# A two-layer decoder block: causal attention computed in 32-row and 32-column pieces, and one set of loads moved into a later block of code

## The chip, the cores and the metric

The kernel runs on one core of one Trainium2 chip. A core has five engines that run beside each other and wait for one another through semaphores: TensorE (PE in the profile; PEld is its loading of weights), VectorE (DVE), ScalarE (ACT), GpSimd (POOL) and SyncE (SP, which here only issues DMAs). The metric is the device time of one execution in microseconds, lower is better.

## The reference

Six sublayers, each of the form x = x + f(layernorm(x)), act on x of 16 batches x 128 tokens x 256 channels in float32: linear attention, cross-attention, a ternary feed-forward, causal attention, a second cross-attention, and a feed-forward of 16 routed experts and a shared one. The causal attention is the one that changes:

```python
Q, K, V = (proj_split(w, b) for w, b in ((q_w, q_b), (k_w, k_b), (v_w, v_b)))   # 16 heads of 16 channels
S = jnp.einsum('hid,hjd->hij', K, Q) * SCALE                                     # SCALE = 16 ** -0.5
decay = jnp.where(delta < 0, 0.0, -delta.astype(jnp.float32) ** ALPHA)           # delta = i - j, ALPHA = 1
S = jnp.where(delta < 0, -jnp.inf, S) + decay
C = jax.nn.softmax(S, axis=-1)
attn = jnp.einsum('hij,hjd->hid', C, V)
return attn @ o_w.T + o_b
```

## The kernel before

The program is a row of blocks of code, one for each sublayer (stage1 to stage6) with a preparing block ahead (stage0) and a storing one behind. Between two blocks all engines meet: no engine starts the next block before every engine, SyncE with its DMA issues too, has come to the end of this one. x stays in SBUF as 16 blocks of 128 rows (one for each batch), and each sublayer leaves the next layernorm, transposed, in hT. Weights lie in two arenas, used in turn.

stage0 loads x, computes the first layernorm and transposes it. Its SyncE list issues the loads of x, of the linear attention's weights (`load_weights(sync, 1)`), and then the weights of the cross-attention (`load_weights(sync, 2)`, six DMAs into arena_even) and three small router tables. In stage1, the linear attention, SyncE has nothing to do. The weights of set 2 are first waited for in stage2.

stage4, the causal attention, is a software pipeline over the 16 blocks of rows. Each engine has a list of steps, written out by hand as `body(i, on)`; `pipeline` runs it with a hardware loop for the middle of the 19 rounds. Each step waits for semaphores and signals one when it is done. For one block of rows:

- `stage_h` (ACT) copies the block's hT; `project_qk` (PE) makes q and k transposed (8 matmuls); `add_bias` (ACT, four activations of 128x128) stores them.
- POOL builds qm: q of each head, with the other heads' rows zeroed by a mask (two tensor operations of 128x1024).
- `scores` (PE, line 1576): for each quad q of four heads one matmul of kT (128 rows) with 512 columns of qm, into one of two banks in turn. Float32 matmuls stand in the profile as two loads of weights and two matmuls each.
- `decayed` (DVE) adds the decay and causal mask while copying to SBUF; `maxima`, `negate` (DVE); `exps` (ACT, 16 activations of 128x128 a block).
- `transpose_p` (PE) transposes the four heads' weights into one bank, `copy_pT` (DVE) stores them; `weigh` (PE, line 1593): for each head the transposed weights are loaded as the stationary operand, and v with a column of ones (17 columns) goes past.
- `invert`, `divide` (DVE), `transpose_ao` (PE), `copy_aoT` (ACT), `project_y` (PE, 2 matmuls), `add_y` (DVE, into x), and the layernorm of the new x: `norm_stats` (DVE), `norm_rstd` (POOL), `norm_apply` (DVE), `norm_transpose` (PE), `norm_store` (ACT).

A round of the pipeline holds the scores of block i, the weighing of block i - 1, the output of block i - 2 and the layernorm of block i - 3.

Of the kernel before, what the change touches and what calls it, by code (L numbers as in the profile page):

```python
# [49 lines left out]
def build_decoder(nc, A, out, stages=6):  # L50
    with ExitStack() as top:
# [54 lines left out]
        def clear_semaphores(pool, stage):  # L106
            for used in stage_sems[stage]:
# [43 lines left out]
        wo4 = c4(KD * D, "p (k n) -> p k n", k=KD)  # L151
        qk4_bias = c4(4)
# [3 lines left out]
        head_rows = c4(P // HD)  # L156
        loads4 = [(wqk4, A["wqk4"].rearrange("(k p) n -> p k n", p=P)), (wv4, A["wv4"].rearrange("(k p) n -> p k n", p=P)),
                  (wo4, A["wo4"].rearrange("(k p) n -> p k n", p=P)), (qk4_bias, A["qk4_bias"]), (v4_bias, A["v4_bias"]),
                  (o4_bias, A["o4_bias"]), (decay4, A["decay4"]), (head_rows, A["head_rows"])]
# [144 lines left out]
        def stage0(c, blocks):  # L304
# [89 lines left out]
        def stage1(c, blocks):  # L394
# [291 lines left out]
            @block.sync  # L686
            def _(sync):
                pass
# [381 lines left out]
        def stage3(c, blocks):  # L1070
# [11 lines left out]
            spare_at = even_at + 4 * 2720  # L1082
# [266 lines left out]
        def stage4(c, blocks):  # L1349

            sem = sem_maker(4, c)
            s = NormSems(sem)
            w = carver(work)
            HT = P // HD
            VW = HD + 1
            qb = w(KD * P, "p (j t) -> p j t", j=KD)
            kT = w(KD * P, "p (j t) -> p j t", j=KD)
            qm = w(H * P, "p (h t) -> p h t", h=H)
            vx = w(H * VW, "p (h e) -> p h e", h=H)
            sm = w(H * P, "p (h t) -> p h t", h=H)  # L1360
            prob = w(H * P, "p (h t) -> p h t", h=H)
            probT = w(H * P, "p (h t) -> p h t", h=H)
            ao = w(D)
            aoT = w(D, "p (j t) -> p j t", j=KD)
            mx = w(H)
            nmx = w(H)
            rz = w(H)
            b_qk, b_v, b_S, b_pT, b_small, b_pv, b_y = bank[0], bank[1], (2, 3), 4, bank[5], bank[6], bank[7]
            copied, qk_ps, qk_sb, q_mask, v_ps, v_sb = sem("hTs"), sem("qk"), sem("qk_sb"), sem("q_mask"), sem("v"), sem("v_sb")
            S_ps, S_decayed, S_max, S_neg, S_exp = sem("S"), sem("S_decayed"), sem("S_max"), sem("S_neg"), sem("S_exp")  # L1370
            pT_ps, pT_sb, pv, z_inv, ao_sb = sem("pT"), sem("pT_sb"), sem("pv"), sem("z_inv"), sem("ao")
            aoT_ps, aoT_sb, y_ps = sem("aoT"), sem("aoT_sb"), sem("y")
            setup, x_bias = sem("setup"), sem("x_bias")
            quad = lambda q: slice(QUAD * q, QUAD * q + QUAD)
            block = blocks.enter_context(nc.Block())

# [5 lines left out]
            def _(act):  # L1382
                wait_weights(act, 4)

                def stage_h(n):
                    act.wait_ge(qk_ps, n)
                    act.wait_ge(v_ps, n)
                    nc.scalar.activation(hTs[:, :, :], hT[:, :, ds(n * P, P)], ACT.Copy).then_inc(copied, 1)

                def exps(n, q):  # L1390
                    wait_past(act, pT_ps, NQ * n + q - 3)
                    act.wait_ge(S_neg, NQ * n + q + 1)
                    for h in range(QUAD):
                        g = QUAD * q + h
                        a = nc.scalar.activation(prob[:, g, :], sm[:, g, :], ACT.Exp, bias=nmx[:, g:g + 1], scale=HD ** -0.5)  # L1395
                    a.then_inc(S_exp, 1)

                def add_bias(n):
                    act.wait_ge(qk_ps, n + 1)
                    act.wait_ge(S_ps, NQ * n)  # L1400
                    act.wait_ge(q_mask, 2 * n)
                    for j in range(2 * KD):
                        dst = qb[:, j, :] if j < KD else kT[:, j - KD, :]
                        a = nc.scalar.activation(dst, b_qk[:, j * P:j * P + P], ACT.Identity, bias=qk4_bias[:, j:j + 1])  # L1404
                    a.then_inc(qk_sb, 1)

                def copy_aoT(n):
                    act.wait_ge(aoT_ps, n + 1)
                    act.wait_ge(y_ps, n)
                    nc.scalar.activation(aoT, b_small[:, 0:D].rearrange("p (j t) -> p j t", j=KD), ACT.Copy).then_inc(aoT_sb, 1)  # L1410

                def body(i, on):
                    if on[0]:
                        stage_h(i)
                    if on[0]:
                        add_bias(i)
                    if on[1]:
                        exps(i - 1, 3)
                    if on[3]:
                        norm_store(act, s, i - 3, b_small)  # L1420
                    if on[2]:
                        copy_aoT(i - 2)
                    if on[0]:
                        exps(i, 0)
                    if on[0]:
                        exps(i, 1)
                    if on[0]:
                        exps(i, 2)
                pipeline(act, 3, body)

            @block.gpsimd
            def _(pool):
                clear_semaphores(pool, 3)
                wait_weights(pool, 4)

                def body(i, on):
                    if on[3]:
                        norm_rstd(pool, s, i - 3)
                    if on[0]:
                        pool.wait_ge(qk_sb, i + 1)  # L1440
                        pool.wait_ge(S_ps, NQ * i)
                        for j in range(KD):
# [1019 lines left out]
```

## Time and profile before

| what | time |
|---|---|
| median of 3 runs | 1563.07 us (1562.5 to 1563.2) |
| the profiled execution, by the clock of the runs | 1562.88 us |
| its span, from the first to the last instruction | 1561.1 us |
| stage4 in it, from 747.2 to 989.8 us | 242.6 us |

The profile is of one execution. Busy times of engines overlap; an engine that is always busy may set the pace, but what counts is which wait ends last at a given place. "Mean ns" of a matmul counts from its start to its modelled end; several are under way at once, so the distance from one start to the next is what a matmul costs in a row of them. The granted clock is TensorE's: 1.00 is 2.4 GHz, 0.50 is 1.2 GHz.

### The profile page before, as it was taken

What the parts mean: (1) busy time and instruction counts of PE and PEld (TensorE: products, weight loads), DVE (VectorE), ACT (ScalarE), POOL (GpSimd) and SP (SyncE); (2) the same over time, 40 slices, a digit from 0 to 9 for tenths busy, and PEclk for the clock granted to TensorE, in tenths of its full rate; (3) what the DMA queues carried; (4) which work ended last, traced back from release to release, by engine and by line L of the source; (5) the groups of instructions that cost most, each with busy time, mean ns of one, the idle gap of its engine ahead of it and who ended that gap; (6) DMA issues with size and microseconds to landing.
All of it is one profiled execution on the core that took longest, in us unless ns stands there. A gap on an engine that the chain in (4) does not pass through costs nothing. (4 is left out here: it accounts for less than half of the span.)

```text
span 1561.1 us, 27098 instructions
## 1 busy us (share of the span) xinstructions
PE 1398.2 (90%) x7494; PEld 1108.2 (71%) x7494; DVE 1022.9 (66%) x3423; ACT 746.8 (48%) x2170; POOL 612.2 (39%) x592
## 2 busy tenths in 40 slices
PE   3887899999999999799799999799999999886793
PEld 1565677777777776688577777578888888674682
DVE  4786678788787886678577777444545455453354
ACT  3333565656566664564445544455555545320230
POOL 3342566566666664254233332021212122207353
PEclk9999999999999999899899999799999999978896
DMA  7002000000000000100400000560000000002455
GB/s 266 1 0 85 3 8 4 5 5 3 5 5 3 5 5 3 36 1 1 136 1 0 0 0 0 159 226 1 14 1 15 1 1 1 1 1 95 132 164 207
DMA packets 55455, 62.46 MB, mean 40 GB/s; under 512 B 4560, under 2 KB 50768, under 8 KB 54864
## 3 DMA queue, kind: packets, MB, share of 16 engines
q1 hardware_dynamic: 51536, 50.95, 10.0%
q0 software_dynamic: 3840, 10.56, 1.9%
q8 instruction: 38, 0.62, 0.2%
q14 instruction: 41, 0.34, 0.1%
HBM read 48.84 MB, written 19.04 MB: 43 GB/s over the span
## 5 line engine op out<-in xcount | busy, mean ns | idle before, releaser
L909 DVE CUSTOM_DVE_ANT_0 work<-work 128x128 f32<-128x128 f32 x512 | 133.1, 313 | 57.6 <-ACT work L852 46.1
L1947 POOL TENSOR_TENSOR arena_odd<-arena_odd,work 128x512 f32<-128x512 f32 x64 | 66.5, 1039 | 246.0 <-DVE work L1902 246.0
L1832 ACT ACTIVATE arena_odd<-arena_odd,work 128x128 f32<-128x128 f32 x256 | 99.6, 390 | 117.9 <-DVE work L1893 117.9
L870 ACT ACTIVATE work<-bank,work 128x128 f32<-128x128 f32 x256 | 113.7, 454 | 54.1 <-DVE work L949 54.1
L250 POOL TENSOR_TENSOR rstd<-var,neg_half 128x1 f32<-128x1 f32 x64 | 37.5, 586 | 217.4 <-DVE var L239 217.4
L1779 PE MATMUL bank<-work,arena_odd 128*128 128x256 f32 x512 | 121.2, 379 | 1.4 <-ACT arena_odd L1839 1.4
L818 PE MATMUL bank<-work 128*128 128x256 f32 x512 | 121.2, 380 | 0.7 <-ACT work L877 0.7
L777 PE MATMUL bank<-ident,work 128*128 128x128 f32 x768 | 105.7, 273 | 10.6 <-POOL work L1051 6.8
L1779 PEld LDWEIGHTS bank<-work,arena_odd 128*128 128x128 f32 x512 | 96.3, 189 | 17.4 <-ACT arena_odd L1839 2.7
L1746 PE MATMUL bank<-h_parts,fold_qk_parts 128*128 128x512 f32 x384 | 104.0, 407 | 3.9 <-DVE h_parts L1877 3.9
L771 PE MATMUL bank<-wq_high_and_h 128*128 128x512 f32 x256 | 105.3, 492 | 0.0
L777 PEld LDWEIGHTS bank<-ident,work 128*128 128x128 f32 x768 | 87.6, 141 | 23.1 <-issue 19.7
L1887 DVE TENSOR_TENSOR arena_odd<-bank,arena_odd 128x512 f32<-128x512 f32 x64 | 44.2, 691 | 90.5 <-PE bank L1755 90.5
L1046 POOL TENSOR_TENSOR work<-work,neg_half 128x4 f32<-128x4 f32 x64 | 67.5, 1054 | 86.7 <-DVE work L921 86.7
L818 PEld LDWEIGHTS bank<-work 128*128 128x128 f32 x512 | 92.3, 190 | 11.5 <-ACT work L877 1.6
L1041 POOL TENSOR_TENSOR work<-work 128x512 f32<-128x512 f32 x64 | 66.6, 1040 | 83.5 <-DVE work L955 83.5
L1395 ACT ACTIVATE work<-work 128x128 f32<-128x128 f32 x256 | 80.1, 394 | 32.6 <-DVE work L1473 31.9
L1755 PEld LDWEIGHTS bank<-work,arena_odd 128*128 128x128 f32 x512 | 67.0, 191 | 31.6 <-issue 30.0
L1056 POOL TENSOR_TENSOR work<-work,neg_half 128x4 f32<-128x4 f32 x64 | 73.8, 1154 | 19.8 <-DVE work L932 19.6
L1746 PEld LDWEIGHTS bank<-h_parts,fold_qk_parts 128*128 128x128 f32 x384 | 67.6, 189 | 16.5 <-issue 2.9
L863 ACT ACTIVATE work<-bank,arena_even 128x512 f32<-128x512 f32 x64 | 44.0, 687 | 68.2 <-PE bank L777 68.2
L1443 POOL TENSOR_TENSOR work<-work,arena_even 128x1024 f32<-128x1024 f32 x32 | 60.2, 1901 | 40.7 <-ACT work L1404 40.7
(286 smaller groups left out, 3583.9 us busy)
## 6 DMA issues: line engine op xcount, KB each, us to landing
h_rows<-in_pad_rows SPq DMA_DIRECT2D x1, 6240.0 KB, 25.4
work<-h_rows SPq DMA_DIRECT2D x12, 520.0 KB, 3.8
x_resid<-in_x SPq DMA_DIRECT2D x4, 512.0 KB, 5.5
arena_even<-in_L_xattn_Wq SPq DMA_DIRECT2D x1, 2048.0 KB, 11.9
arena_even<-in_L_xattn_Wo SPq DMA_DIRECT2D x1, 2048.0 KB, 19.5
arena_odd<-in_L_ffn_w_gate_up SPq DMA_DIRECT2D x1, 2048.0 KB, 8.5
arena_odd<-in_wqT SPq DMA_DIRECT2D x1, 2048.0 KB, 7.9
arena_odd<-in_L_xattn_Wo SPq DMA_DIRECT2D x1, 2048.0 KB, 11.4
```

Source lines behind the costliest of these rows:

```text
L771: m = nc.tensor.matmul(bank[b_q][:, :], hp[:, part, k, :], wt[:, k, q * T4:(q + 1) * T4], start=(j == 0), stop=(j == len(terms) - 1))
L777: t = nc.tensor.transpose(bank[ps][:, h * P:h * P + P], src[:, h, :], ident[:, :])
L818: m = nc.tensor.matmul(b_y[:, 0:D], oT[:, q % 2, h, :], fold[:, QUAD * q + h, :], start=(q == 0 and h == 0), stop=(q == NQ - 1 and h == QU ...
L870: a = nc.scalar.activation(prob[:, q % 2, h, :], bank[b_S][:, h * P:h * P + P], ACT.Exp, bias=nmx[:, g:g + 1], scale=rq[:, g:g + 1], accum ...
L909: t = nc.vector.tensor_tensor_reduce(junk[:, h, :], v, v, 1.0, 0.0, ALU.mult, ALU.add, ssq[:, QUAD * q + h:QUAD * q + h + 1])
L1046: nc.gpsimd.tensor_tensor(rk[:, quad(q)], msq_k[:, quad(q)], neg_half[:, 0:QUAD], ALU.pow).then_inc(k_r, 1)
L1056: nc.gpsimd.tensor_tensor(rq[:, quad(q)], msq_q[:, quad(q)], neg_half[:, 0:QUAD], ALU.pow).then_inc(q_r, 1)
L1395: a = nc.scalar.activation(prob[:, g, :], sm[:, g, :], ACT.Exp, bias=nmx[:, g:g + 1], scale=HD ** -0.5)
L1746: m = nc.tensor.matmul(b_proj[p % 2][:, :], wt[:, k, p % 16, :], hp[:, part, k, :], start=(j == 0), stop=(j == len(terms) - 1))
L1755: m = nc.tensor.matmul(bank[b_S][:, h * P:h * P + P], qT[:, u // 4 % 2, h, b * P:b * P + P], ctxT[:, g % 2, b, :], start=True, stop=True)
L1779: m = nc.tensor.matmul(b_y[b // 2][:, b % 2 * D:b % 2 * D + D], oT[:, h, :], fold[:, QUAD * q + h, :], start=(opens and h == 0), stop=(clo ...
L1832: a = nc.scalar.activation(prob[:, u % 4, h, :], prob[:, u % 4, h, :], ACT.Exp, bias=nmx[:, u % 4, h:h + 1], accum_out=z[:, u % 4, h:h + 1])
```

## The change

Two things are changed.

First, `load_weights(sync, 2)` and the router tables' loads go from stage0's SyncE list to stage1's, which was empty. Ahead of the first two fences: the SyncE list around the end of stage0, before and after (L2392 and L2366 are the branches at the end of a block, L686 and L683 that at the start of stage1).

```order
L195 DMA arena_odd<-in_ln_b 128x256
L195 DMA arena_odd<-in_head_block 128x128
L195 DMA arena_even<-in_L_xattn_Wq 128x2x2048
L195 DMA arena_even<-in_L_xattn_Wk 128x2048
L195 DMA arena_even<-in_wvT 128x16x128
L195 DMA arena_even<-in_L_xattn_Wo 128x16x256
L195 DMA arena_even<-in_gq 128x1
L195 DMA arena_even<-in_gk 128x1
L332 DMA centroids<-in_centroids 128x32
L332 DMA gate_bias<-in_gate_bias 128x16
L332 DMA rank<-in_rank 128x16
L2392 UNCONDITIONAL_BRANCH
```

```order
L196 DMA arena_odd<-in_ln_b 128x256
L196 DMA arena_odd<-in_head_block 128x128
L2366 UNCONDITIONAL_BRANCH
L683 UNCONDITIONAL_BRANCH
L196 DMA arena_even<-in_L_xattn_Wq 128x2x2048
L196 DMA arena_even<-in_L_xattn_Wk 128x2048
L196 DMA arena_even<-in_wvT 128x16x128
L196 DMA arena_even<-in_L_xattn_Wo 128x16x256
L196 DMA arena_even<-in_gq 128x1
L196 DMA arena_even<-in_gk 128x1
L688 DMA centroids<-in_centroids 128x32
L688 DMA gate_bias<-in_gate_bias 128x16
```

Nine DMA issues have moved from ahead of the meeting of all engines at the end of stage0 to behind it.

Second, stage4 is written anew. The decay and mask are put into the score banks by TensorE itself (a matmul of an identity with a table of 512 columns, in the float32r format), and the scores are added to them: for quad q only the 32 rows of k from 32q on are used, two heads side by side at a time, and the four quads have a bank each. q is stored twice, each time with one head of a pair zeroed, by six activations instead of four and POOL's two; the softmax is normalised ahead of the transposes (`sums` and `invert` on DVE, `scale_p` on POOL); two of the four copies of transposed weights go to ACT. In `weigh`, v (16 columns and 16 zeros) is the stationary operand and the transposed weights go past; the four heads of a quad write to the four groups of 32 partitions of one bank, and the result is already transposed, so that `divide` and `transpose_ao` fall away. `project_y` takes four matmuls with a wo4 that has zero rows. The hardware loop is gone: all 20 rounds are written out. Below, TensorE's list around the scores of one block, before and after (banks by number; in the first, L1583 is `transpose_p`, L1600 `transpose_ao`, L1569 `project_v`, L1607 `project_y`; in the second, L1570 is `transpose_p`, L1579 `weigh`, L1589 `project_y`, L1556 the decay).

```order
L1593 MATMUL bank6<-work 128x17 x4
L1583 MATMUL bank4<-ident,work 128x128 x4
L1576 MATMUL bank2<-work 128x512
L1600 MATMUL bank5<-ident,work 128x128 x2
L1576 MATMUL bank3<-work 128x512
L1576 MATMUL bank2<-work 128x512
L1576 MATMUL bank3<-work 128x512
L1569 MATMUL bank1<-arena_even,hTs 128x256 x2
L1583 MATMUL bank4<-ident,work 128x128 x4
L1593 MATMUL bank6<-work 128x17 x8
L1607 MATMUL bank7<-arena_even,work 128x256 x2
```

```order
L1589 MATMUL bank1<-arena_even,work 128x256 x4
L1570 MATMUL bank6<-ident,work 128x128 x4
L1579 MATMUL bank7<-work 32x128 x4
L1556 MATMUL bank2<-decay_parts_5220 128x512
L1556 MATMUL bank3<-decay_parts_5220 128x512
L1556 MATMUL bank4<-decay_parts_5220 128x512
L1556 MATMUL bank5<-decay_parts_5220 128x512
L1561 MATMUL bank2<-work 128x256
L1561 MATMUL bank3<-work 128x256
L1561 MATMUL bank4<-work 128x256
L1561 MATMUL bank5<-work 128x256
```

Four matmuls of 512 columns, two banks in turn, have become four of float32r and eight of 256 columns over four banks (the last four L1561 stand once more behind them), and the weighing of 17 columns a head one of 128 columns into 32 partitions.

The core of the diff (stage4's removed lines stand in the listing above; of added lines those on names and shapes are cut):

```diff
             load_weights(sync, 1)
-            load_weights(sync, 2)
-            for dst, src in ((cent[:, :, :], A["centroids"].rearrange("p (k e) -> p k e", k=KD)),
-                             (gate_bias[:, :], A["gate_bias"]), (rank[:, :], A["rank"])):
-                sync.dma_start(dst, src).then_inc(router_in, 16)
...
         def _(sync):
-            pass
+            load_weights(sync, 2)
+            for dst, src in ((cent[:, :, :], A["centroids"].rearrange("p (k e) -> p k e", k=KD)),
+                             (gate_bias[:, :], A["gate_bias"]), (rank[:, :], A["rank"])):
+                sync.dma_start(dst, src).then_inc(router_in, 16)
...
+    RG = 32
+    b_qk, b_v, b_S, b_pT, b_oT = bank[0], bank[1], bank[2:6], 6, bank[7]
+    b_h, b_y = b_qk[:, 0:D], b_v[:, D:2 * D]
+    def pT_stored(eng, n, q):
+        wait_past(eng, pT_act if q % 2 else pT_dve, 2 * n + q // 2 + 1)
...
     def _(act):
...
         def exps(n, q):
+            wait_past(act, pT_ps, NQ * (n - 2) + q + 1)
             act.wait_ge(S_neg, NQ * n + q + 1)
...
+                a = nc.scalar.activation(prob[:, n % 2, g, :], b_S[q][:, h * P:h * P + P], ACT.Exp, bias=nmx[:, g:g + 1])
         def add_bias(n):
...
+            for j in range(KD):
+                nc.scalar.activation(kT[:, j, :], b_qk[:, (KD + j) * P:(KD + j + 1) * P], ACT.Identity, bias=k4_bias[:, j:j + 1])
+                for side in range(2):
+                    a = nc.scalar.activation(qm[:, j, side, :], b_qk[:, j * P:j * P + P], ACT.Identity,
+                                             bias=q_bias[:, 2 * j + side:2 * j + side + 1], scale=head_side[:, side:side + 1])
+        def copy_oT(n):
+            act.wait_ge(o_ps, NQ * n + NQ)
+            wait_past(act, y_ps, n)
+            nc.scalar.activation(oT, b_oT[:, :].rearrange("p (q t) -> p q t", q=NQ), ACT.Copy).then_inc(oT_sb, 1)
...
     def _(pool):
...
+        def scale_p(n, q):
+            pool.wait_ge(z_inv, 2 * n + q // 2 + 1)
+            v = prob[:, n % 2, quad(q), :]
+            nc.gpsimd.tensor_tensor(v, v, rz[:, quad(q)].unsqueeze(2).to_broadcast([P, QUAD, P]), ALU.mult).then_inc(scaled, 1)
...
     def _(dve):
...
+        def maxima(n, q):
+            dve.wait_ge(S_ps, NQ * n + q + 1)
+            nc.vector.tensor_reduce(nmx[:, quad(q)], b_S[q][:, :].rearrange("p (h t) -> p h t", h=QUAD), AX_X, ALU.max,
+                                    negate=True).then_inc(S_neg, 1)
+        def sums(n, q):
+            dve.wait_ge(S_exp, NQ * n + q + 1)
+            nc.vector.tensor_reduce(z[:, quad(q)], prob[:, n % 2, quad(q), :], AX_X, ALU.add).then_inc(z_sum, 1)
...
     def _(pe):
...
+        def scores(n):
+            pe.wait_ge(setup, 3)
+            for q in range(NQ):
+                wait_past(pe, S_exp, NQ * (n - 1) + q + 1)
+                nc.tensor.matmul(b_S[q][:, :], ident_r, decay_r, start=True, stop=False)
+            pe.wait_ge(qk_sb, n + 1)
+            for j in range(KD):
+                for q in range(NQ):
+                    rows = slice(q * RG, q * RG + RG)
+                    m = nc.tensor.matmul(b_S[q][:, 2 * j * P:2 * (j + 1) * P], kT[rows, j, :],
+                                         qm[rows, j, :, :].rearrange("p s t -> p (s t)"), start=False, stop=(j == KD - 1))
...
         def weigh(n, q):
...
+            pT_stored(pe, n, q)
             for h in range(QUAD):
+                m = nc.tensor.matmul(b_oT[h * RG:h * RG + RG, q * P:q * P + P],
+                                     vx[:, n % 2, h // 2 * (H // 2) + 2 * q + h % 2, :], probT[:, QUAD * q + h, :], start=True, stop=True)
...
         def project_y(n):
...
+            for q in range(NQ):
+                m = nc.tensor.matmul(b_y, oT[:, q, :], wo4[:, q, :], start=(q == 0), stop=(q == NQ - 1))
```

The new lists, each engine's steps of a round i in order:

- PE: scores(i), weigh(i - 2, 3), norm_transpose(i - 3), transpose_p(i - 1, 0), project_v(i), transpose_p(i - 1, 1), weigh(i - 1, 0), project_qk(i + 1), transpose_p(i - 1, 2), weigh(i - 1, 1), project_y(i - 2), transpose_p(i - 1, 3), weigh(i - 1, 2)
- ACT: copy_oT(i - 2), norm_store(i - 3), exps(i, 0), exps(i, 1), copy_pT(i - 1, 1), exps(i, 2), exps(i, 3), add_bias(i + 1), copy_pT(i - 1, 3)
- DVE: maxima(i, 0), copy_pT(i - 1, 0), maxima(i, 1 to 3), copy_v(i), sums(i, 0), sums(i, 1), invert(i, 0), copy_pT(i - 1, 2), sums(i, 2), sums(i, 3), invert(i, 1), add_y(i - 2), norm_stats(i - 2), norm_apply(i - 2)
- POOL: scale_p(i, 0), scale_p(i, 1), norm_rstd(i - 2), scale_p(i, 2), scale_p(i, 3)

## Rows read from the trace of the kernel before

**Rows 1.** The page's head.

```profile
span 1561.1 us, 27098 instructions
```

**Rows 2.** Stretches of the span: the first row names the columns.

```profile
core 0: us, PE busy (x) PEld busy (x) DVE busy (x) ACT busy (x) POOL busy (x), PEclk, DMA share, GB/s
20.20:27.20 7.00, 0.00 (x0) 0.00 (x0) 0.00 (x0) 0.02 (x1) 0.00 (x0) 1.00 1.03 379
747.20:789.95 42.75, 36.11 (x190) 26.26 (x191) 29.13 (x57) 19.91 (x62) 11.25 (x6) 0.91 0.37 124
789.95:953.25 163.30, 159.52 (x1010) 124.22 (x1009) 128.51 (x313) 85.12 (x276) 51.67 (x36) 1.00 0.00 0
953.25:989.80 36.55, 27.50 (x147) 21.47 (x146) 18.27 (x53) 9.98 (x31) 5.91 (x6) 0.73 0.00 0
```

**Rows 3.** Order of time, stage0 to stage1: start us, us, engine, line, operation.

```profile
6.94 0.56 SPq L195 DMA_DIRECT2D arena_odd<-in_head_block  x1
...
10.07 11.75 SPq L195 DMA_DIRECT2D arena_even<-in_L_xattn_Wo  x1
...
19.43 0.69 DVE L319 COPY hT<-bank 128x512 f32<-128x512 f32 x1 [1.75 <-PE bank L380]
...
26.33 0.43 SPq L332 DMA_DIRECT2D rank<-in_rank  x1
27.18 0.42 ACT L433 ACTIVATE hTs<-hT 128x256 f32<-128x256 f32 x1 [8.05 <-PEq L2392]
```

**Rows 4.** DMA issues by line: KB each, median us to landing.

```profile
arena_odd<-in_head_block SPq DMA_DIRECT2D x1, 64.0 KB, 7.6
```

**Rows 5.** Groups between 789.95 and 953.25: xcount | busy us, mean ns | idle, releasers.

```profile
L1576 PE MATMUL bank<-work 128*128 128x512 f32 x96 | 49.6, 618 | 2.8 <-DVE work L1461 1.8
...
L1478 DVE COPY work<-bank 128x512 f32<-128x512 f32 x48 | 33.1, 689 | 21.7 <-PE bank L1583 21.7
...
L1467 DVE TENSOR_REDUCE work<-work 128x4 f32<-128x512 f32 x48 | 32.8, 683 | 0.4
L1583 PE MATMUL bank<-ident,work 128*128 128x128 f32 x192 | 29.2, 275 | 1.0
```

**Rows 6.** Groups of the whole span, of other stages.

```profile
L1041 POOL TENSOR_TENSOR work<-work 128x512 f32<-128x512 f32 x64 | 66.6, 1040 | 83.5 <-DVE work L955 83.5
...
L1218 ACT ACTIVATE work<-bank 128x512 f32<-128x512 f32 x32 | 19.1, 597 | 32.1 <-PE bank L1307 32.1
```

**Rows 7.** Order of time, one round of stage4.

```profile
857.70 1.97 PEld L1562 LDWEIGHTS bank<-hTs,arena_even 128*128 128x128 f32 x16
...
859.58 0.47 PEld L1583 LDWEIGHTS bank<-ident,work 128*128 128x128 f32 x4
...
860.02 0.97 PEld L1593 LDWEIGHTS bank<-work 128*128 128x128 f32 x8
860.05 1.14 ACT L1404 ACTIVATE work<-bank,arena_even 128x128 f32<-128x128 f32 x4 [2.93 <-PE bank L1562]
...
866.66 3.77 ACT L1395 ACTIVATE work<-work 128x128 f32<-128x128 f32 x12 [1.52 <-DVE work L1473]
...
867.57 1.03 PE L1569 MATMUL bank<-arena_even,hTs 128*128 128x256 f32 x4
868.43 0.60 PE L1583 MATMUL bank<-ident,work 128*128 128x128 f32 x4
```

**Rows 8.** Order of time, stage3: float32r matmuls of 512 columns, and what follows.

```profile
713.08 1.70 PEld L1307 LDWEIGHTS bank<-parts,w_ternary 128*128 128x128 f32 x8
...
714.81 1.13 PEld L1319 LDWEIGHTS bank<-w_ternary,parts 128*128 128x128 f32 x8
```

**Rows 9.** Order of time, the start and the end of stage4.

```profile
747.92 3.75 PE L1562 MATMUL bank<-hTs,arena_even 128*128 128x128 f32 x16 [1.66 <-ACT hTs L1388]
...
985.59 0.42 DVE L1483 TENSOR_TENSOR x_resid<-x_resid,bank 128x256 f32<-128x256 f32 x1 [4.68 <-PE bank L1607]
...
989.13 0.38 ACT L268 ACTIVATE hT<-bank 128x256 f32<-128x256 f32 x1 [5.77 <-PE bank L263]
```

More of the change, by code:

```diff
@@ L1368, in stage4 @@
[L1368 to L1372, printed above, removed]
+            oT = w(NQ * P, "p (q t) -> p q t", q=NQ)
@@ L1419, in body @@
+                act.wait_ge(setup, 4)
+                add_bias(0)
+                def body(i, on):
+                    if on[2]:
+                        copy_oT(i - 2)
                     if on[3]:
-                        norm_store(act, s, i - 3, b_small)
-                    if on[2]:
-                        copy_aoT(i - 2)
+                        norm_store(act, s, i - 3, b_h)
                     if on[0]:
                         exps(i, 0)
-                    if on[0]:
                         exps(i, 1)
+                    if on[1]:
+                        copy_pT(i - 1, 1)
@@ L1427, in body @@
                     if on[0]:
                         exps(i, 2)
-                pipeline(act, 3, body)
+                        exps(i, 3)
+                    if i + 1 < NB:
+                        add_bias(i + 1)
+                    if on[1]:
+                        copy_pT(i - 1, 3)
+                bodies(body)
             @block.gpsimd
@@ L1508, in body @@
                     if on[1]:
[L1509 to L1521 removed]
+                        copy_pT(i - 1, 0)
@@ L1522, in body @@
+                    if on[0]:
+                        for q in range(1, NQ):
+                            maxima(i, q)
+                        copy_v(i)
+                        sums(i, 0)
+                        sums(i, 1)
+                        invert(i, 0)
                     if on[1]:
                         copy_pT(i - 1, 2)
-                    if on[1]:
-                        copy_pT(i - 1, 3)
                     if on[0]:
-                        decayed(i, 0)
-                    if on[0]:
-                        maxima(i, 0)
@@ L1546, in body @@
-                    if on[0]:
-                        copy_pT(i, 0)
-                    if on[0]:
-                        maxima(i, 3)
-                pipeline(dve, 3, body)
+                        sums(i, 2)
+                        sums(i, 3)
+                        invert(i, 1)
+                    if on[2]:
+                        add_y(i - 2)
+                        norm_stats(dve, s, i - 2)
+                        norm_apply(dve, s, i - 2)
+                    if i == 0:
+                        for g in range(NG):
+                            xg = x[:, QUAD * g:QUAD * g + QUAD, :]
+                            nc.vector.tensor_tensor(xg, xg, o4_bias.unsqueeze(1).to_broadcast([P, QUAD, D]), ALU.add).then_inc(x_bias, 1)
@@ L1588, in weigh @@
                         pe.wait_ge(v_sb, n + 1)
[L1589 to L1590 removed]
+                        wait_past(pe, oT_sb, n)
+                    pT_stored(pe, n, q)
                     for h in range(QUAD):
[L1592 to L1601 removed]
@@ L1611, in body @@
                     if on[0]:
-                        project_qk(i)
+                        scores(i)
+                    if on[2]:
+                        weigh(i - 2, 3)
+                    if on[3]:
+                        wait_past(pe, s.hT, i - 3)
+                        pe.wait_ge(qk_sb, min(i + 1, NB))
+                        norm_transpose(pe, s, i - 3, b_h)
+                    if on[1]:
+                        transpose_p(i - 1, 0)
+                    if on[0]:
+                        project_v(i)
@@ L1640, in body @@
[L1640 to L1646 removed]
+                        weigh(i - 1, 2)
+                bodies(body)
         def stage5(c, blocks):
@@ L2419, in layout @@
     blocks = lambda v: np.ascontiguousarray(np.reshape(v, (2, P)).T)
+    side = t[:, None] // HD % 2 == np.arange(2)[None, :]
+    wo4 = np.zeros((NQ, QUAD, 32, D), np.float32)
+    for head, rows_of in enumerate(np.reshape(a["L1_attn_o_w"].T, (H, HD, D))):
+        wo4[head % 8 // 2, head // 8 * 2 + head % 2, 0:HD] = rows_of
     below = t[:, None] >= t[None, :]
```

251 lines of the change are left out of this document (80 added, 171 removed).

## The prediction

> **What bounds the kernel now.** I read the stretches first, then the order of time at the two places the change touches, then the groups of stage4's steady part. At the start, no engine does anything between 20.2 and 27.2 us while DMAs run [rows 2]: DVE has stored the last of hT at 20.12, but SyncE is still issuing the cross-attention's weights (one issue alone holds it for 11.75 us) and its last router table at 26.33 to 26.76; ACT starts stage1 at 27.18, 0.42 later [rows 3]. So SyncE's list bounds there, not data: the last DMA that stage1 needs was issued at 6.94 and takes about 7.6 us to land [rows 3, 4].
>
> In stage4's steady part 12 blocks take 163.30 us, 13.61 each, and TensorE is busy for 159.52 of it at the full clock (1.00, its 2.4 GHz level), DVE for 128.51 and ACT for 85.12 [rows 2]. TensorE is the bound. Its largest idle item is small, 2.8 us in 12 blocks, while DVE and ACT wait for it [rows 5].
>
> **The loads' move.** Nine DMA issues leave the end of stage0. With 20.12 as the last end and 0.42 for the meeting, stage1 starts at 20.54 instead of 27.18: 6.6 us less. What hides them then is stage1, whose SyncE list was empty; nobody waits for them before stage2. If SyncE is held by full queues again, that now stands beside stage1's work. The gain is 0 if the weights of set 1 land only at 27; the rows say about 15. I take 6.6.
>
> **Stage4, TensorE per block.** I use the distance from one start to the next [rows 7]. Projection of q and k: 1.88 (857.70 to 859.58). Four transposes: 0.44, so 1.76 for four quads. Two transposes of the layernorm: 0.22. v: 0.86 (867.57 to 868.43), so 0.215 for a pass of 256 columns, of which a float32 matmul has two; `project_y` now has four such matmuls, 1.72 instead of 0.86. Decay: four float32r matmuls of 512 columns at 1.73 / 8 = 0.216 [rows 8], 0.86 in all. These parts come to 7.30.
>
> Before, the same sum has 3.44 for the scores (eight passes of 512 columns a block, 96 in 12 blocks [rows 5], at twice 0.215), 4 x 0.97 for the weighing [rows 7], 0.86 for y and 0.22 for the transposes of the output: 13.12 against 13.61 measured. I carry the 0.49 over as waits.
>
> The scores are now 16 passes of 256 columns, the weighing 32 of 128 (an estimate: half of 0.215). One after another these take 3.44 + 3.44, as much as before, and everything added makes the block dearer. They are cheaper only if passes on different 32 rows, or into different 32 partitions, run at the same time, and the trace of before has none such: the rows name 128 x 128 for each matmul [rows 5, 7, 8]. So two ends: one after another 6.88; four at once 0.86 + 0.86 = 1.72. I take a value between, from the order in which they stand: a call's two passes use the same part of the array and follow each other, so only the second pass of one call and the first of the next can share time. Then 8 calls take 9 slots instead of 16, 1.94, and four calls of `weigh` 5 instead of 8, 2.15 for four quads: 4.09.
>
> A change between whole array and parts may empty it. There are nine a block (into the scores, from them to `weigh`, out of it, and in and out of three more `weigh`). The price of one lies between 0 and what a transpose lasts beyond its spacing, 0.275 - 0.11 = 0.165 [rows 5, 7]: 0 to 1.5 a block. No row is nearer to one end; I take 0.7. The Trainium skill, page TensorEngine Tiling (Array Packing), section Key Properties, says that changing the tiling mode drains TensorE, which speaks against this change; it gives no price, no run here shows it, and the sum would be the same with the upper end in place of the middle, 0.8 a block more.
>
> Sum: 7.30 + 4.09 + 0.49 + 0.7 = 12.6 a block (11.9 to 13.4 with the bounds of the nine).
>
> **Do the others keep up?** ACT's chain closes a loop: from the start of the score matmuls, the scores (1.94), the last `weigh` of the block before last (0.54) and signals (0.4); `copy_oT` 0.6 [rows 6] and `norm_store` 0.4; 16 exps at 3.77 / 12 = 0.31, 5.0, with 0.4 of waiting for the second maxima, which stand behind a copy of transposed weights on DVE; `copy_pT` 0.6; six activations of `add_bias` at 0.285, 1.7 [rows 7]; then the next scores may start. That is 11.6, below 12.6 by 1.0: hidden. DVE has ten operations of 512 columns (0.69 each [rows 5]; maxima from PSUM taken as the same), about 7, and some 3 of small ones and of the layernorm's chain, 10: hidden. Queued behind `add_y`, which waits for `project_y` late in the round, is the next block's first maximum; the norm's chain of about 3 us ends some 1.5 after the next scores began, when the first of them are just ready. POOL's four `scale_p` at 1.04 [rows 6] are used a round later. Masking on POOL, `decayed`, `negate` and `divide` go; none was the bound.
>
> **Stage4 in all.** Before: 42.75 + 163.30 + 36.55 = 242.6 [rows 2], that is 14 rounds of 13.61 and 52. After: the first projection ends at 751.7 (half clock, 3.75 for 16 passes [rows 9]), six `add_bias` later the first scores start, 6.4 into the stage. Round 0 is a chain without overlap, at the 1.2 GHz level: scores 3.9, maximum 0.7, exps 5.0, `add_bias` 1.7: 11.3. Round 1 about 12.5. Then 14 rounds. Behind them four times transposes, copy and two signals (0.44 + 0.69 + 0.3 = 1.4): 5.8; the last `weigh`, `copy_oT` and y at the low clock, 4.8 with two signals; 1.0 for what is left of round 15's output; and the chain from `add_y` to the stored hT, 985.59 to 989.51 [rows 9], 3.9. Together 30.2 + 15.5 = 46. So 46 + 14 x 12.6 = 222, which is 20 less than before (9 to 30 less).
>
> Sum: 20 + 6.6 = 27 us less. The profiled execution took 1562.88 with a span of 1561.1 [rows 1], 1.8 around it, and stands at the median 1563.07: 1536, and 1526 to 1547 by the bounds.
>
> **Rivals.**
> - *Four at once.* All four parts work at the same time: 7.30 + 1.72 + 1.2 = 10.2 a block, where ACT's chain (about 10.4 with shorter scores) is the bound: 46 + 14 x 10.5 = 193, 50 less, with the loads 1507. For it: every call names other rows or partitions and another bank or partition range. Against it: the two passes of a call. The Trainium skill, page TensorE: Matmul & The Clock Gate, section Part 3: Packing small matmuls — row/col tiling, states that matmuls on different row or column groups run at the same time, four row tiles 3.07 times as fast and three column tiles 2.38 times; by these figures 3.44 + 3.44 becomes 2.57, a block 11.1 and the time about 1515, an estimate from that page. No run here shows it; it also says that matmuls start and end in program order, which agrees with the slots above.
> - *Only one kind overlaps*, rows or columns: 13.9 or 14.1 a block, stage4 as long as before, 1554 to 1556: the loads alone.
> - *None overlaps* (slower): 7.30 + 6.88 + 0.49 + 0.7 = 15.4 a block, 46 + 216 = 262, 19 more; with the loads 1575, and 1586 with the nine changes at their upper price. It decides from 14.5 a block on, where 46 + 14 x 14.5 eats the 6.6 of the loads. For it: nothing in the trace shows two matmuls at once. Against it: TensorE is one array of 128 x 128 of which a call fills a quarter, and operands and results of neighbours are disjoint.
> - *The loads bring nothing*: stage1 waits for its weights, or SyncE for queue space, until 27 as before. Then 1543.
>
> **Chances.** Pairs of passes 0.56; four at once 0.12; one kind 0.13; none 0.14; loads without effect 0.05. A measurement of this kernel tells 0.2% from no change, 3.1 us. Only the cases "one kind" at dear changes and "none" at free ones come near 1563, together 0.05; slower 0.13; faster 0.82. The range goes from 1508, which leaves out half of "four at once", to 1572, which leaves out most of "none".
>
> **What would show it.** Right: stage1's first activation near 20.5 and no stretch without engines there; a steady round of 12 to 13.4 us in stage4 with TensorE busy all through; successive score matmuls into different banks starting about 0.11 to 0.13 apart on average instead of 0.215; `weigh`'s eight passes in about 0.55. Wrong: starts 0.215 apart (none overlaps); gaps above 0.17 at each change of kind; a TensorE that waits for `add_bias` or for `copy_pT` (then ACT or DVE is the bound); stage1 still starting near 27.

## The result and the profile after

The changed kernel takes 1518.15 us (median of 4 runs, 1517.82 to 1520.72), the kernel before took 1563.13 beside it (1562.5 to 1565.86): ratio 0.9709, 95% interval 0.9695 to 0.9723. That is 45 us less. The forecast was 1536, 27 less, with a range from 1508 to 1572. The direction and both sources of the gain are as forecast; the size of one of them is not.

The page's head, and the stretches that answer to [rows 2] (us, then busy time and count of PE, PEld, DVE, ACT and POOL, granted clock, DMA share, GB/s): the seven microseconds that no engine worked in, then stage4's start, steady part and end.

```profile
span 1516.0 us, 26964 instructions
```

```profile
20.20:27.20 7.00, 4.34 (x8) 2.08 (x8) 2.72 (x8) 1.31 (x3) 5.65 (x3) 1.00 0.79 288
739.80:779.35 39.55, 32.80 (x236) 24.48 (x236) 28.61 (x51) 24.63 (x78) 12.20 (x11) 0.86 0.41 134
779.35:901.20 121.85, 118.18 (x1079) 87.11 (x1078) 101.03 (x220) 90.28 (x286) 50.93 (x56) 1.00 0.01 2
901.20:944.50 43.30, 32.39 (x255) 22.20 (x254) 24.06 (x57) 18.04 (x53) 12.85 (x15) 0.86 0.00 1
```

Stage4 takes 204.7 instead of 242.6, 37.9 less. Its 11 steady blocks take 121.85, 11.08 each instead of 13.61; from one block's scores to the next's it is 11.06 in all of them but one (11.28). The other 7 us are gone before stage4 begins. Order of time at the start, as in [rows 3]:

```profile
19.56 0.69 DVE L320 COPY hT<-bank 128x512 f32<-128x512 f32 x1 [1.76 <-PE bank L377]
...
20.54 0.42 ACT L430 ACTIVATE hTs<-hT 128x256 f32<-128x256 f32 x1 [1.28 <-PEq L2366]
...
22.54 7.96 SPq L196 DMA_DIRECT2D arena_even<-in_L_xattn_Wo  x1
```

Stage1 starts at 20.54 instead of 27.18, to the hundredth what was worked out. The issue that held SyncE for 11.75 holds it for 7.96 now, with stage1 running beside it.

One steady block of TensorE in order of time (start, us from the first start to the last end, line, form, count; a float32 matmul is two passes, counted singly). Lines 1561 and 1579 are the scores and the weighing, 1556 the decay, 263 and 264 the layernorm's transposes, 1570 the transposes of weights, 1549 v, 1541 q and k, 1589 y.

```profile
856.77 1.15 PE L1561 MATMUL bank<-work 32*128 32x256 f32 x16
857.85 0.43 PE L1579 MATMUL bank<-work 128*32 128x128 f32 x8
858.51 0.30 PE L263 MATMUL bank<-ident,h_sb 128*128 128x128 f32 x1 [0.24 <-DVE h_sb L257]
858.65 0.27 PE L264 MATMUL bank<-ident,h_sb 128*128 128x128 f32 x1
858.76 0.60 PE L1570 MATMUL bank<-ident,work 128*128 128x128 f32 x4
859.20 1.03 PE L1549 MATMUL bank<-arena_even,hT 128*128 128x256 f32 x4
860.30 0.63 PE L1570 MATMUL bank<-ident,work 128*128 128x128 f32 x4
860.86 0.43 PE L1579 MATMUL bank<-work 128*32 128x128 f32 x8
861.21 2.05 PE L1541 MATMUL bank<-hT,arena_even 128*128 128x128 f32 x16
...
866.71 1.20 PE L1556 MATMUL bank<-decay_parts 128*128 128x512 f32 x4
867.83 0.48 PE L1561 MATMUL bank<-work 32*128 32x256 f32 x2
```

The 16 score passes take 1.08 until the next kind starts, where the forecast's 9 slots would take 1.94 and four slots 0.86 (a slot is the time that one pass needs before the next can start on the same part, 0.216 here); the 8 passes of a weighing take 0.35 to the next kind, where two slots of 0.107 would take 0.21. Asked for 0.3 us of this stretch alone, the trace shows four score passes there, and they start within 0.02:

```profile
856.77 0.50 PE L1561 MATMUL bank<-work 32*128 32x256 f32 x4
```

The next four start at 857.09, then 857.31 and 857.53: four slots, each shared by four passes. All four parts work at once.

The groups of the steady part with which TensorE and DVE wait for each other:

```profile
L1473 DVE TENSOR_REDUCE work<-bank 128x4 f32<-128x512 f32 x44 | 28.1, 679 | 0.0
...
L1489 DVE COPY work<-bank 128x512 f32<-128x512 f32 x22 | 15.2, 691 | 6.0 <-PE bank L1570 5.5
...
L257 DVE TENSOR_SCALAR h_sb<-x_resid,mv,rstd 128x256 f32<-128x256 f32 x11 | 12.3, 1119 | 8.0 <-POOL rstd L251 8.0
...
L263 PE MATMUL bank<-ident,h_sb 128*128 128x128 f32 x11 | 3.3, 300 | 2.8 <-DVE h_sb L257 2.8
```

`norm_apply` (L257) lasts 1.12 each, and TensorE waits for it in every block, 2.8 us in 11. The maxima from PSUM take 0.68, as the forecast took them.

### The profile page after: what moved, and what is told of

The parts are those of the page before. It is cut to its first block and busy times, and to the rows that moved or that the text cites. A ratio compares the mean times of both kernels' runs of the same rounds, so it can differ in the third digit from the quotient of the medians.

```text
span 1516.0 us, 26964 instructions
## 1 busy us (share of the span) xinstructions
PE 1358.4 (90%) x7718; PEld 1070.0 (71%) x7718; DVE 1000.6 (66%) x3330; ACT 764.7 (50%) x2218; POOL 619.5 (41%) x624
## 3 DMA queue, kind: packets, MB, share of 16 engines
q1 hardware_dynamic: 51936, 51.21, 10.4%
## 5 line engine op out<-in xcount | busy, mean ns | idle before, releaser
L870 ACT ACTIVATE work<-bank,work 128x128 f32<-128x128 f32 x256 | 113.7, 454 | 54.2 <-DVE work L949 54.2
L777 PE MATMUL bank<-ident,work 128*128 128x128 f32 x768 | 105.7, 273 | 10.6 <-POOL work L1051 7.0
L1449 POOL TENSOR_TENSOR work<-work 128x512 f32<-128x512 f32 x64 | 67.8, 1081 | 90.8 <-DVE work L1484 90.8
L1041 POOL TENSOR_TENSOR work<-work 128x512 f32<-128x512 f32 x64 | 66.6, 1040 | 83.6 <-DVE work L955 83.6
L1397 ACT ACTIVATE work<-bank,work 128x128 f32<-128x128 f32 x256 | 71.3, 398 | 14.0 <-DVE work L1473 13.9
```

The lines of the kernel that those rows point to most:

```text
L777: t = nc.tensor.transpose(bank[ps][:, h * P:h * P + P], src[:, h, :], ident[:, :])
L870: a = nc.scalar.activation(prob[:, q % 2, h, :], bank[b_S][:, h * P:h * P + P], ACT.Exp, bias=nmx[:, g:g + 1], scale=rq[:, g:g + 1], accum ...
L1397: a = nc.scalar.activation(prob[:, n % 2, g, :], b_S[q][:, h * P:h * P + P], ACT.Exp, bias=nmx[:, g:g + 1])
L1449: nc.gpsimd.tensor_tensor(v, v, rz[:, quad(q)].unsqueeze(2).to_broadcast([P, QUAD, P]), ALU.mult).then_inc(scaled, 1)
```

## Experiments

All times are medians of 5 to 8 runs; the changed kernel's 1518.15 is the comparison, and the ratio is to the kernel before on the same chip (whose median went from 1563.1 to 1565.1 between chips, so ratios compare better than medians). What no edit in stage4 touches, from stage5's first activation to the end, takes 570 us in some executions and up to 578 in others. So an edit in stage4 is judged by its block first, the distance from one block's first score pass to the next's, which at the full clock repeats to 0.02 in nearly all rounds.

**1. The loads alone, and everything but the loads.**

```
stage0, end of SyncE's list:    load_weights(sync, 1)
first edit, changed kernel:   +   load_weights(sync, 2); three router tables
stage1, SyncE's list:
first edit:                   -   load_weights(sync, 2); three router tables
second edit, kernel before:   +   load_weights(sync, 2); three router tables (and - in stage0)
```

> The changed kernel with the loads of the second set of weights and the router tables put back at the end of stage0. Theory 'the two parts add up': stage1's first activation goes from 20.54 back to 27.2, and everything after it by the same 6.6 us, stage4 as long as in the changed kernel (204.7): 1518.15 + 6.6 = 1524.8. Rival 'stage1 gives some of it back' (SyncE's issues beside stage1, or waits of other loads, cost there): stage2 began 5.99 earlier and not 6.64, so 1518.15 + 6.0 = 1524.1. Rival 'the later lead grew because of it' (stage4 began 7.3 earlier): 1525.5.

> The kernel before with the moved loads alone. If the two parts are independent: 1563.13 - 6.6 = 1556.5, stage1 beginning near 20.5 and stage4 as long as before (242.6). If the loads matter only together with the new stage4, 1563 and no difference.

With the loads back: 1527.71 (ratio 0.9759, 0.9741 to 0.9778), 0.0050 +- 0.0023 above the changed kernel's, 8 +- 4 us. Its trace, around stage1's start:

```profile
25.95 0.43 SPq L333 DMA_DIRECT2D rank<-in_rank  x1
26.80 0.42 ACT L434 ACTIVATE hTs<-hT 128x256 f32<-128x256 f32 x1 [7.67 <-PEq L2367]
```

The first activation is 6.26 later than in the changed kernel, stage2's 6.35, stage5's 5.76. With the loads alone: 1558.55 (0.9958, 0.9942 to 0.9973), 7 +- 2 us below the kernel before; stage1 starts at 20.48:

```profile
20.48 0.42 ACT L429 ACTIVATE hTs<-hT 128x256 f32<-128x256 f32 x1 [1.28 <-PEq L2391]
```

So the two parts add up within the noise, and the loads are worth 6 to 8.

**2. Which passes run at once.** Four edits of one line each:

```
scores by rows:     -  for j in range(KD):  for q in range(NQ):
                    +  for q in range(NQ):  for j in range(KD):
one row group:      -  rows = slice(q * RG, q * RG + RG)
                    +  rows = slice(0, RG)
two row groups:     +  rows = slice(q // 2 * RG, q // 2 * RG + RG)
one column group:   -  b_oT[h * RG:h * RG + RG, q * P:q * P + P]
                    +  b_oT[q * RG:q * RG + RG, h * P:h * P + P]   (rows of wo4 to match)
```

> The changed kernel with the two loops over the score matmuls exchanged: the two calls (four passes) on one group of 32 rows now follow each other, then the next group. Theory 'each group of rows takes its passes from a queue of its own' (what the starts in fours say): the four groups still run beside each other, the 16 passes still take about 0.9 us from first start to the end, and the time stays at 1518 +- 3. Rival 'in order, and only neighbours on different rows share time' (the rule of the prediction): 13 slots of 0.215 = 2.8 instead of 0.86, 1.9 more a block; 14 rounds: 1518 + 27 = 1545. Rival 'a short look ahead' (a pass can pass one or two that are held up, not four): between them, 1525 to 1540.

> The changed kernel with all eight score matmuls reading the same 32 rows of keys and queries, instead of four groups of 32 (the scores of twelve heads are then those of four others, so the output isn't the reference's; number, shape and banks of the matmuls stay). Theory 'different groups of 32 rows run at the same time': the 16 passes need 16 slots instead of 4, 12 x 0.216 = 2.6 more a block, of which up to 0.3 goes into waits of TensorE that are there already: 13.35 to 13.65 a block, 1518 + 14 x 2.3 to 2.6 = 1550 to 1554. Rival 'a pass over 32 rows is short by itself': no change.

> The changed kernel with the score matmuls spread over two groups of 32 rows instead of four or one (the first eight heads' scores are taken from one group of rows, the last eight's from another, so the output isn't the reference's; number, shape and banks of the matmuls stay). It settles what made one group so dear: 13.35 a block, as by the slots, in rounds at the full clock, and 14.7 or 16.2 where the granted clock fell to 0.5 behind the row of score passes. Theory 'a group's passes queue, groups run beside each other': 8 slots, 0.86 more than with four groups, up to 0.3 of it in waits that are there: 11.6 to 11.9 a block. If the clock stays (a quarter of the rows for half as long): 1518 + 8 to 12 = 1526 to 1530. If it falls here too, in some rounds: blocks of 13 and more among them, 1535 to 1560.

> The changed kernel with the four matmuls of one weighing written to the same 32 partitions, side by side in columns (the rows of the output weights are laid out to match; work and number of instructions are unchanged). Theory 'different groups of 32 columns run at the same time': a weighing goes from 2 slots of 0.107 to 8, 0.64 more, four a block 2.57, 14 rounds: 1518 + 36 = 1554. Rival 'the eight passes are short for another reason' (32 columns of weights make a pass of 128 rows cheap whatever partitions they go to): no change, 1518 +- 3.

*Scores by rows*: 1517.54 (0.9705, 0.9686 to 0.9724), the block 11.06: no difference. Order of time, its scores:

```profile
856.77 0.52 PE L1561 MATMUL bank<-work 32*128 32x256 f32 x4
```

That is again one answer for the first 0.3 us: four passes have started by 856.81, 0.013 apart, and the 16 are through in 1.10. In the program the first four passes all stand on the first 32 rows now. On one group of rows passes start 0.216 apart (next edit), so these four are the first passes of four groups: passes 1, 5, 9 and 13 in the program's order. The spacing says the same: 0.0067 in the changed kernel, where two passes of a group stand ahead of the next group's first, 0.0133 here, where four do. So in both orders a pass is handed out some 0.003 behind the one before it in the program, and one that its own rows hold up does not hold up those of other rows. The reason behind the forecast's pairs (a call's second pass delays the next call) falls here.

*One row group*: 1579.56 (1.0088, 1.0074 to 1.0102), 0.9% slower than the kernel before, and 25 above the upper end (1554) of the theory that fits the rest. First the scores of a round at the full clock, then whole rounds, and then the pieces of one of them:

```profile
850.78 3.71 PE L1561 MATMUL bank<-work 32*128 32x256 f32 x16
```

```profile
819.80:836.10 16.30, 16.30 (x99) 12.12 (x98) 9.28 (x20) 8.33 (x26) 4.64 (x6) 0.79 0.00 1
836.10:850.75 14.65, 14.65 (x99) 11.27 (x98) 9.28 (x20) 8.22 (x26) 4.63 (x6) 0.88 0.00 1
850.75:864.10 13.35, 13.27 (x99) 10.08 (x98) 9.28 (x20) 8.12 (x26) 4.62 (x6) 1.00 0.01 1
...
864.13:867.00 2.87, 2.87 (x14) 2.50 (x14) 1.46 (x2) 0.00 (x0) 2.49 (x3) 0.99 0.00 0
867.00:869.00 2.00, 2.00 (x12) 0.91 (x11) 0.35 (x1) 0.00 (x0) 0.00 (x0) 0.50 0.00 0
869.00:871.50 2.50, 2.50 (x13) 2.19 (x10) 0.72 (x2) 2.01 (x6) 0.00 (x0) 0.50 0.00 0
871.50:873.70 2.20, 2.20 (x15) 1.24 (x13) 2.20 (x5) 1.52 (x5) 0.00 (x0) 0.50 0.00 0
873.70:880.35 6.65, 6.65 (x56) 5.17 (x52) 4.55 (x13) 4.81 (x16) 2.13 (x3) 1.00 0.01 4
```

At the full clock the block is 13.35, as the slots say: 2.29 more, 2.6 less the wait that it covers. But in 11 of the 13 rounds from 774.44 to 970.27 the granted clock falls to 0.50 (its 1.2 GHz level) near the end of the row of score passes or behind it and comes back within the round, 3 to 7 us later; such a round takes 14.5 to 14.7 or 16.2 to 16.3. Together the 11 rounds take 22 us more than 13.35 each. So the slots were right, and most of the 25 us on top is the clock.

*Two row groups* tells the slots and the clock apart. Its scores:

```profile
863.73 2.10 PE L1561 MATMUL bank<-work 32*128 32x256 f32 x16
```

All steady blocks take 11.73, at the full clock, within the 11.6 to 11.9 expected; the scores last 2.03 to the next kind, against 1.08 with four groups and 3.65 with one. The 14 blocks of 0.67 more give 9.4 us; by the ratios it is 0.0068 +- 0.0029 slower than the changed kernel, 11 +- 5 us. The median, 1532.68 (0.9777, 0.9751 to 0.9802), is 5 above 1518.15 + 9.4; in its profiled execution stage5's first activation to the end took 574.8 instead of 570.2.

*One column group*: 1555.66 (0.9925, 0.9902 to 0.9947), 1554 expected. A weighing:

```profile
864.52 1.06 PE L1579 MATMUL bank<-work 128*32 128x128 f32 x8
```

Eight slots of 0.109 instead of two, the block 13.32, 2.26 more (2.57 less the wait in front of `norm_transpose`, which the longer weighing covers). Rows and columns each are worth some 2.3 to 2.6 a block; with either alone in one group, most or all of stage4's gain is gone. What it is worth that the rounds are written out, without the hardware loop, was not tried by itself; TensorE's idle time in the steady part before was 163.30 - 159.52 = 3.8 us in 12 blocks, so there it is 0.3 a block at most.

**3. The changes between whole array and parts, and what hides them.** Where the seven pieces of a round stand in TensorE's program:

```
changed kernel:  scores, weigh 3 | norm_transpose, tp 0, v, tp 1 | weigh 0 | qk, tp 2 | weigh 1 | y, tp 3 | weigh 2
pairs:           scores, weigh 2, weigh 3 | norm_transpose, tp 0, v, tp 1, qk, tp 2 | weigh 0, weigh 1 | y, tp 3
all four:        scores, weigh 0 to 3 | norm_transpose, tp 0, v, tp 1, qk, tp 2, y, tp 3
norm later:      scores, weigh 3 | tp 0, norm_transpose, v, ... as in the changed kernel
DVE's order:     (DVE) sums 2, add_y, norm_stats, sums 3, norm_apply, invert 1
                 instead of sums 2, sums 3, invert 1, add_y, norm_stats, norm_apply
```

> The changed kernel with the four weighings of a block issued in two pairs (0 and 1 behind the third transposes, 2 and 3 behind the next block's scores) instead of one by one: four changes between whole array and parts fewer a block (five instead of nine), no arithmetic changed. Theory 'each change costs 0.1 to 0.2' (read from the starts: 0.09 before the first pass behind a change, and another 0.02 to 0.12 before the second): 0.64 less a block, 10.4, 1518 - 14 x 0.64 = 1509. Rival 'TensorE only passes the time of another chain there' (ACT's, about 10.5 to 10.8, now ends later because the weighing that copy_oT waits for is longer): 1514 to 1518.

> The changed kernel with all four weighings of a block behind the next block's scores: six changes fewer a block (three instead of nine). By the price of the changes alone 0.95 less a block, 10.1, 1518 - 13 = 1505. But the last weighing, for which ACT's copy_oT waits at the head of its round, ends 0.4 to 0.6 later behind the scores, and ACT's chain (scores and weighing 1.9, copy and store 1.1, exps 5.0, copies 0.6, add_bias 1.7, signals 0.4 = 10.7) becomes the bound: 10.7 a block, 1518 - 5 = 1513. So more than in the pairs if the changes alone decide, less if ACT's chain does.

> The changed kernel with the layernorm's two transposes issued behind the first four transposes of the weights instead of ahead of them. Theory 'the idle 0.3 in front of norm_transpose (it waits for norm_apply, which takes 1.12 beside POOL) is on the path': the 0.3 is filled, 10.75 a block, 1518 - 4 = 1514. Rival 'the wait moves on' (norm_store and with it ACT's exps start 0.4 later, or TensorE then waits for the first copy of transposed weights instead): 1517 to 1520.

> The changed kernel with another order on DVE alone: sums(i,3) stands between norm_stats and norm_apply (it fills DVE's wait of 0.7 for rstd) and invert(i,1) behind norm_apply, so that POOL has no scale_p to run while norm_apply does. Theory 'norm_apply takes 1.12 instead of 0.41 because it runs beside POOL's scale_p, and its end is what TensorE waits for at norm_transpose': norm_apply back to 0.41, its end 1 us earlier in the round, the wait gone, 10.6 to 10.75 a block, 1518 - 4 to 6 = 1512 to 1514. Rival 'the length of norm_apply comes from its operands (x_resid's place, the per-row scalars), not from POOL': still 1.12, its end only 0.3 earlier.

*Pairs* 1519.73 (0.9707, 0.9693 to 0.9721) and *all four* 1519.07 (0.9702, 0.9684 to 0.9719): no gain that these runs can tell; the blocks are 10.82 and 10.79 instead of 11.06, so only 0.25 of the 0.64 and 0.95 expected. ACT was named as the chain behind it. For the pairs that is wrong: their scores wait for none of ACT's work. The row that grew is this (waits between 776.80 and 896.15 of the pairs: us, times, longest):

```profile
PE bank L263 <- DVE h_sb L257: 6.6, 11, 0.9
```

It was 2.8. In all four it grew further, and there the scores do wait for ACT's `add_bias` (L1406) as well, a quarter as long (between 778.11 and 897.20):

```profile
PE bank L263 <- DVE h_sb L257: 7.3, 11, 1.0
...
PE bank L1561 <- ACT work L1406: 1.8, 11, 0.2
```

Most of the time went to the wait for `norm_apply`: DVE and TensorE close a loop (`norm_apply`, `norm_transpose`, the first transposes, DVE's copy of them, and all that DVE has to do in a round), and it lasts about as long as TensorE's own work.

*Norm later* opens that loop, since the first transposes no longer stand behind `norm_transpose`: 1513.21 (0.9656, 0.9639 to 0.9673), the block 10.57, and TensorE busy all of the steady part:

```profile
782.46:898.81 116.35, 116.35 (x1079) 87.09 (x1078) 100.97 (x220) 89.11 (x286) 50.94 (x56) 1.00 0.01 2
```

It gained 0.49, more than the 0.3 of the wait itself, because the wait behind it (for DVE's copy of the first transposes, ahead of the second ones) went too: in the changed kernel the second transposes start 1.10 behind v, which takes 0.86, and here 0.89. So TensorE's own sum is 10.57.

*DVE's order*: 1515.38 (0.9678, 0.9659 to 0.9697), the block 10.78. Its `norm_apply`:

```profile
L257 DVE TENSOR_SCALAR h_sb<-x_resid,mv,rstd 128x256 f32<-128x256 f32 x12 | 5.0, 412 | 1.1
```

With POOL idle beside it, it takes 0.41 again instead of 1.12, with the same operands: the length came from POOL's `scale_p`. (The kernel before, without a `scale_p`, had 0.41 too.) In the changed kernel it starts 0.07 behind a `scale_p` and ends soon after that one is through:

```profile
857.18 2.09 POOL L1449 TENSOR_TENSOR work<-work 128x512 f32<-128x512 f32 x2
857.25 1.12 DVE L257 TENSOR_SCALAR h_sb<-x_resid,mv,rstd 128x256 f32<-128x256 f32 x1 [0.72 <-POOL rstd L251]
```

The Trainium skill, page SBUF — State Buffer, section SBUF: two separate sides, says that some of DVE's operations and POOL's share a pair of ports under an exclusive lock for a whole instruction. The two rows agree (one `scale_p` is 1.04, so the first ends at 858.2, `norm_apply` at 858.4). The wait for it is gone; that for the first copy stays (the second transposes start 1.10 behind v here too), which is why this edit alone gains 0.28 and not 0.49.

**4. Together.** *Norm later* and *DVE's order* in one kernel, with all four weighings in a row or in two pairs:

> Three edits together: all four weighings behind the next block's scores (three changes between whole array and parts a block instead of nine), the layernorm's transposes behind the first transposes of the weights, and DVE's order with sums(i,3) ahead of norm_apply. If the six changes saved were hidden only by the chain add_y, norm_stats, rstd, norm_apply, norm_transpose, copy_pT of DVE: TensorE's sum goes to 10.57 - 0.95 = 9.6 and the block to 9.7 to 10.1, 1518 - 14 x 1.0 to 1.3 = 1500 to 1504. If ACT's chain bounds (scores, weighing, copy_oT, norm_store, exps, add_bias): 10.3 to 10.7, 1506 to 1512.

> The same three edits, with the weighings in two pairs (five changes a block instead of nine) in place of all four together: copy_oT is released 0.45 earlier than with all four, TensorE's sum is 10.57 - 0.64 = 9.93. If TensorE's sum decides: 9.95 a block, 1518 - 14 x 1.1 = 1503, 5 slower than all four together. If ACT's chain does, it is 0.2 to 0.4 a block ahead of all four together.

All four: 1501.84 (0.9597, 0.9575 to 0.9620), block 9.96. Two pairs: 1501.25 (0.9592, 0.9574 to 0.9611), block 10.07. Both are below the changed kernel with intervals apart from its own, some 17 us, and not apart from each other. In the two pairs TensorE is busy throughout:

```profile
778.50:899.30 120.80, 120.80 (x1178) 96.17 (x1177) 99.55 (x241) 96.14 (x312) 55.51 (x60) 1.00 0.01 2
```

Here four changes fewer than in *norm later* take 0.50 off a block, and TensorE waits in neither (DVE's order, new here too, can only take off waits): 0.125 a change. All four in a row would save 0.25 more by that; it saves 0.11, and its trace has the rest, 0.14 a block, as TensorE's wait for `add_bias`:

```profile
PEld bank L1564 <- ACT work L1406: 7.1, 12, 0.6
...
PE bank L1564 <- ACT work L1406: 1.7, 11, 0.2
```

That is ACT's chain, which bounds here at 9.96 a block.

## Why the prediction was right, and where it was not

The direction and both sources of the gain came as forecast; how far passes overlap did not. That 1518 lies in the range is owed to its lower end, drawn at 1508 to take in half of the rival "four at once"; the sum with its own bounds gave 1526 to 1547. Of the signs named for being right, the start of stage1 came; the block (11.06 against 12 to 13.4) and the weighing (0.35 against 0.55) came out below theirs.

**Loads**: right, 6.6 forecast, 6.64 at the place and 6 to 8 in the time; the weights of stage1 were there at 20.5.

**The pairs of passes: the term that was mis-sized.** For scores and weighing the forecast took 4.09 a block, on the reason that a call's two passes follow each other on the same part. The traces show 4 slots of 0.216 and 8 of 0.11, 1.7: the rival "four at once", given 0.12. Exchanging the score loops shows why: a group of rows takes its passes in turn, and passes of other groups go by them. Both price bounds (6.88 and 1.72) stood in the forecast; choosing the value between by a rule of order that no row showed was the mistake, 2.4 a block. The Trainium skill, page TensorE: Matmul & The Clock Gate, section Part 3: Packing small matmuls — row/col tiling, gives 3.07 for four row tiles and 2.38 for three column tiles, and the block of 11.1 worked out from them came nearest, partly by luck, since that sum has no waits and 0.49 were there. The same page's order of starts and ends, which the forecast found in agreement with its slots, does not hold between the passes of float32 calls here: the loops exchanged changed nothing. Measured are 3.65 / 1.08 = 3.4 for four row groups against one, and 0.99 / 0.35 = 2.8 for four column groups, with the change behind them.

**The nine changes**: 0.7 forecast; 0.125 each, 1.1 in all, in the upper half of 0 to 0.165. That they cost something agrees with the Trainium skill, page TensorEngine Tiling (Array Packing), section Key Properties.

**Waits**: 0.49 carried over, 11.06 - 10.57 = 0.49 measured, but by luck: the old waits went, and the loop through DVE that makes the new ones was not seen. The forecast had DVE's 10 hidden under TensorE's 12.6. DVE is busy 9.2 a block; with TensorE down at 10.6 its loop shows, and it holds 0.7 that no row of before had in this place, `norm_apply` beside `scale_p` (1.12 instead of 0.41).

**TensorE's sum**: 7.30 + 1.72 + 1.1 = 10.1 against 10.57. The 0.4 left over stands around the scores, as far as the starts tell: from the decay's first pass to the first score 1.12 instead of 0.86, and the scores 1.08 instead of 0.86. So the change into the scores is dearer than 0.125, the price found at the weighings; it was not measured by itself.

**ACT's chain**: hidden in the changed kernel, as forecast; its 11.6 (10.4 with short scores) was too long, since with all four weighings in a row and the norm moved it bounds at 9.96.

**Stage4**: 14 x 11.06 + 49.9 instead of 14 x 12.6 + 46: 21.6 less in the blocks, 3.9 more in what lies around them, in all 17.7 of the 18 us by which 1536 was too high. The part ahead of the 14 blocks took 28.95 instead of 30.2, what lies behind them some 21 instead of 15.5.

**The rivals with less overlap**: *one row group* and *one column group* are the rival "only one kind", priced at 1554 to 1556. With only the scores overlapping it came (1555.66). With only the weighing overlapping the slots came too, but the clock's fall, which no term had, made the kernel 0.9% slower than before. With neither overlapping nothing was run.

## What to carry to other kernels

Small matmuls on different row or column groups ran four at a time here, those on row groups in either order of their calls. What decided was how many groups the work was spread over. So price such a change by the fullest group, plus a price for each change between whole array and parts (0.125 here), and put the tiled calls next to each other. When the bound falls by a fifth, go through every loop that was within a fifth of it, and ask who waits for whom once round: here one operation of 1.12 us on another engine took back half or more of what two regroupings should have saved, until it was moved out of the loop.

## What the runs showed of the hardware that was not expected

- A row of float32 score passes on only 32 of the 128 rows for 3.65 us came with a fall of the granted clock to 0.50 in 11 rounds of 13; the same passes for 2.03 us on two groups, or 1.08 on four, did not. It cost 22 us in those rounds, beside 14 x 2.29 = 32 for the missing overlap. What exactly the clock answers to stays open.
- DVE's subtract and multiply by per-row scalars, 128 x 256 from SBUF to SBUF, takes 0.41 alone and 1.12 beside POOL's 128 x 512 multiply, though they share no data; DVE's 128 x 512 sums beside POOL's multiply kept their 0.68.
